# Block 0's two norms from one set of statistics, table loads of constants as a stage of their own, and another place for ScalarE's table load in the planner

### Which function is being tuned?

```python
def _layernorm(x, axis=-1, eps=1e-05):
    m = jnp.mean(x, axis=axis, keepdims=True)
    v = jnp.var(x, axis=axis, keepdims=True)
    return (x - m) / jnp.sqrt(v + eps)

def _ln(x, w, b):
    m = x.mean(-1, keepdims=True)
    v = ((x - m) ** 2).mean(-1, keepdims=True)
    return (x - m) * jax.lax.rsqrt(v + 1e-06) * w + b

# attention stack on h = _layernorm(x), x is (2, 1024, 128), 16 heads of 8
for l in range(4):
    xn = _ln(h, ln1_w[l], ln1_b[l])
    h = h + _attn(xn, ...)          # causal, relative positions, softmax over 1024 keys
    fn = _ln(h, ln2_w[l], ln2_b[l])
    h = h + gelu_exact(fn @ W1[l].T + b1[l]) @ W2[l].T + b2[l]
x = x + h
# then a mixture of 8 experts and a shared one on _layernorm(x), top 2, tanh gelu
x = x + moe(_layernorm(x))
```

### Which lines change?

- Block 0's statistics are taken once, from x itself. From the variance v two roots are worked out together, of v + 1e-5 and of v(1 + 1e-6) + 1e-5 * 1e-6, and both norms are a centring of x: one into `a_centred` (for the projection), one in place into `h`. The centring into `h` is a stage of its own (`x_centre`).
- SyncE's stage `first` ends with the load of `rot`; the rest of x and the constant tables are a new stage, `table`, and only what reads them comes after it in the planner. `first` has a length of 3300 ns with 900 ns to landing (8000 before), and `squares` of layer 0 comes after it.
- The planner adds a table load of ScalarE (1283 ns) to the end of a stage that changes the table, no longer to the time at which the stage can start.

```diff
@@ -211,7 +211,7 @@
 ACT_PAIRS, DVE_BANKS = 2, 3
 BANKS_OF = {"act": ACT_PAIRS, "dve": DVE_BANKS}
 TO_READER, TO_ARRAY, TO_OTHER, NEW_SHAPE, NEW_TABLE = 260, 160, 70, 95, 1283
-LANDING = {"shift": 2000, "store": 3300, "load": 4000}
+LANDING = {"first": 900, "shift": 2000, "store": 3300, "load": 4000}
 SLACK = {"pe": 200, "act": 300, "dve": 300, "pool": 300, "sp": 300}
 
 
@@ -274,10 +274,14 @@
     def full(name, ns, bank, *after):
         add("pe", name, ns, *after, bank=bank, shape="full")
 
-    add("sp", ("first",), 8000)
+    add("sp", ("first",), 3300)
+    add("sp", ("table",), 9300, ("sp", ("first",)))
     for b, (t0, n) in enumerate(BLOCKS):
-        add("dve", ("x", b), n * 720 + 2000, ("sp", ("first",)), b and ("dve", ("x", b - 1)),
-            b and ("dve", ("a", 0, "centre")))
+        if b == 0:
+            add("dve", ("x", b), n * 410 + 2500, ("sp", ("first",)))
+            add("dve", ("x_centre",), n * 310, ("dve", ("a", 0, "centre")))
+        else:
+            add("dve", ("x", b), n * 720 + 2000, ("sp", ("table",)), ("dve", ("x", 1) if b == 2 else ("x_centre",)))
     for name in (("rot",), ("shift", 0), ("wd", 0), ("late",), ("wa", 1), ("wd", 1)):
         add("sp", name, 300, ("sp", ("load", 0, 1)))
     for l in range(2, L):
@@ -303,17 +307,18 @@
     in_turn = k and ("pe", ("a", before, "v"))
     selected = own and ("dve", ("a", k, "select"))
 
-    add("dve", ("a", k, "stats"), n * 410 + 360 + 1500 * a_short(k),
-        ("dve", ("d", k - NB, "down") if k >= NB else ("x", 2 if k else 0)),
-        k and (a_centred_by(before), ("a", before, "centre")))
+    if k:
+        add("dve", ("a", k, "stats"), n * 410 + 360 + 1500 * a_short(k),
+            ("dve", ("d", k - NB, "down") if k >= NB else ("x", 2)), (a_centred_by(before), ("a", before, "centre")))
     if k % NB == 0:
-        add("dve", ("a", k, "squares"), 1300, k and ("dve", ("a", k - NB, "scale")), l and ("sp", ("wa", l)))
+        add("dve", ("a", k, "squares"), 1300, k and ("dve", ("a", k - NB, "scale")),
+            ("sp", ("wa", l) if l else ("first",)))
         full(("a", k, "scale"), 100, "dve", ("dve", ("a", k, "squares")), in_turn)
         add("dve", ("a", k, "scale"), 1800)
     if not a_short(k):
         add("pool", ("a", k, "newton"), NEWTON * 4 * 280, ("dve", ("a", k, "stats")))
     add(a_centred_by(k), ("a", k, "centre"), n * (400 if a_centred_by(k) == "dve" else 800),
-        ("dve", ("a", k, "stats")) if a_short(k) else ("pool", ("a", k, "newton")),
+        ("dve", ("x", 0) if k == 0 else ("a", k, "stats")) if a_short(k) else ("pool", ("a", k, "newton")),
         k and ("pe", ("a", before, "turn")))
     full(("a", k, "turn"), n * 224, "act", (a_centred_by(k), ("a", k, "centre")), in_turn)
     add("act", ("a", k, "turn"), 350 + 0.84 * width, before >= REGULAR and ("dve", ("a", before, "select")))
@@ -361,7 +366,7 @@
         if not half:
             diag = k < REGULAR and k0 + columns == (tiles_of(k)[qt] + 1) * P
             add("pe", ("max", q, i), in_rows(len(heads) * columns) + 10 + diag * (10 + in_rows(P * len(heads))),
-                i == 0 and ("sp", load_of(k, s)), last and ("pe", (*last[:2], last[2] - 1 if last[2] % 2 else last[2])),
+                i == 0 and ("sp", load_of(k, s)), q == i == 0 and ("sp", ("table",)), last and ("pe", (*last[:2], last[2] - 1 if last[2] % 2 else last[2])),
                 bank="dve", shape="rows")
         masked, merges = k >= REGULAR and k0 == HALF * slot_of(k), two_chunks(k) and i == len(items) - 1
         add("dve", ("max", q, i), 105 + 1.04 * columns * len(heads) + 170 * masked + 260 * merges, last and ("dve", last),
@@ -404,6 +409,7 @@
     add("act", ("d", k, "context"), 260 + 0.84 * width, ("sp", ("wd", l)))
     full(("d", k, "out"), n * 224, "dve", ("act", ("d", k, "context")))
     add("pool", ("d", k, "row1"), 200 + 2.1 * width, ("sp", ("wd", l)), k and ("pool", ("d", before, "row1")),
+        k == 0 and ("dve", ("x_centre",)),
         (a_centred_by(k), ("a", k, "centre")) if k < REGULAR else ("dve", ("a", REGULAR + 2 * slot_of(k), "select")))
     add("dve", ("d", k, "out"), 160 + 1.04 * width, ("pool", ("d", k, "row1")))
     add("dve", ("d", k, "stats"), n * 410 + 360 + 1500 * short, ("dve", ("d", k, "out")),
@@ -497,8 +503,6 @@
                 at = max(at, reader.end + TO_ARRAY)
         if engine == "pe" and shape != stage.shape:
             at += NEW_SHAPE
-        if stage.table and table != stage.table:
-            at += NEW_TABLE
         return at
 
     filled = set()
@@ -514,7 +518,7 @@
                     choice = at, stage
         at, stage = choice
         engine = stage.engine
-        stage.end = free[engine] = at + stage.ns
+        stage.end = free[engine] = at + stage.ns + NEW_TABLE * (stage.table not in (None, table))
         orders[engine].append(stage.name)
         waiting[engine].remove(stage)
         shape = stage.shape if engine == "pe" else shape
@@ -750,11 +754,15 @@
                 dve.wait_ge(chain, at + 2)
                 nc.vector.scalar_tensor_tensor(r, w, 1.5, r, ALU.add, ALU.mult).then_inc(chain, 1)
 
-        def centre(ops, dst, src, moments, root, i):
-            return ops.tensor_scalar(dst, src, moments[:, i, 0:1], root[:, 1, i:i + 1], ALU.subtract, ALU.mult)
-
-
-        LN_X = sum(ln_ops(n, True) + n for _, n in BLOCKS)
+        def centre(ops, dst, src, moments, root, i, mean=None):
+            mean = i if mean is None else mean
+            return ops.tensor_scalar(dst, src, moments[:, mean, 0:1], root[:, 1, i:i + 1], ALU.subtract, ALU.mult)
+
+
+
+
+        LN_FIRST = 2 * BLOCKS[0][1] + 3 + 3 * NEWTON
+        LN_X = LN_FIRST + BLOCKS[0][1] + sum(ln_ops(n, True) + n for _, n in BLOCKS[1:])
 
         def bank_of(*use):
 
@@ -793,6 +801,12 @@
         def a_centre(eng, ops, k):
 
             tiles = block_tiles(k)
+            if k == 0:
+                eng.wait_ge(ln_x, LN_FIRST)
+                for i in range(len(tiles)):
+                    last = centre(ops, a_centred[:, i, :], h[:, i, :], a_moments, a_root, len(tiles) + i, i)
+                last.then_inc(a_normed, 1)
+                return
             eng.wait_ge(ln_a, A_LN[k] + ln_ops(len(tiles), a_short(k)))
             if k > 0:
 
@@ -1134,6 +1148,8 @@
             if name == "row1":
                 pool.wait_ge(wd_in[layer_of(k)], N_WD)
 
+                if k == 0:
+                    pool.wait_ge(ln_x, LN_FIRST + n)
                 if k < REGULAR:
                     pool.wait_ge(a_normed, k + 1)
                 else:
@@ -1539,16 +1555,16 @@
         def first_loads(sp):
             xv = x_d.rearrange("(t p) c -> p t c", p=P)
 
-            def load_x(b):
-                t0, n = BLOCKS[b]
-                sp.dma_start(h[:, t0:t0 + n, :], xv[:, t0:t0 + n, :]).then_inc(x_in[b], 16)
-
-            load_x(0)
+            sp.dma_start(h[:, 0:BLOCKS[0][1], :], xv[:, 0:BLOCKS[0][1], :]).then_inc(x_in[0], 16)
             load_a_weights(sp, 0)
             sp.dma_start(ident[:, :], ident_d).then_inc(ident_in, 16)
             sp.dma_start(rot[:, :, 0:BANK], rot_d[:, :, 0:BANK]).then_inc(rot_in, 16)
-            load_x(1)
-            load_x(2)
+
+        def load_tables(sp):
+            xv = x_d.rearrange("(t p) c -> p t c", p=P)
+            for b in range(1, NB):
+                t0, n = BLOCKS[b]
+                sp.dma_start(h[:, t0:t0 + n, :], xv[:, t0:t0 + n, :]).then_inc(x_in[b], 16)
             for dst, src in ((shift_ident[:, :], shiftid_d), (ident64[:, :, :], ident64_d), (mask_b[:, :, :], maskb_d)):
                 sp.dma_start(dst, src).then_inc(mask_in, 16)
 
@@ -1574,11 +1590,39 @@
         def load_expert(sp, e):
             sp.dma_start(we[:, e, :], we_d[e]).then_inc(we_in, 16)
 
+        def first_statistics(dve):
+
+            n = BLOCKS[0][1]
+            var, root = a_moments[:, 0:n, 1], a_root
+            for i in range(n):
+                nc.vector.bn_stats(a_stat[:, i, :], h[:, i, :]).then_inc(ln_x, 1)
+            dve.wait_ge(ln_x, n)
+            for i in range(n):
+                nc.vector.bn_aggr(a_moments[:, i, :], a_stat[:, i, :]).then_inc(ln_x, 1)
+            dve.wait_ge(ln_x, 2 * n)
+            nc.vector.tensor_scalar(root[:, 0, 0:n], var, EPS_OUT, None, ALU.add).then_inc(ln_x, 1)
+            nc.vector.tensor_scalar(root[:, 0, n:2 * n], var, 1 + EPS_LAYER, EPS_OUT * EPS_LAYER, ALU.mult, ALU.add)\
+              .then_inc(ln_x, 1)
+            dve.wait_ge(ln_x, 2 * n + 2)
+            nc.vector.tensor_scalar(root[:, 1, 0:2 * n].bitcast(I32), root[:, 0, 0:2 * n].bitcast(I32), -0.5,
+                                    float(0x5f3759df), ALU.mult, ALU.add).then_inc(ln_x, 1)
+            short_newton_steps(dve, ln_x, 1 - 2 * n, 2 * n, root)
+
+        def first_centre(dve):
+
+            n = BLOCKS[0][1]
+            dve.wait_ge(ln_x, LN_FIRST)
+            for i in range(n):
+                centre(nc.vector, h[:, i, :], h[:, i, :], a_moments, a_root, i).then_inc(ln_x, 1)
+
```

(5 more changed lines are left out.)

### What did one profiled run look like?

How to read it: one execution, slowest core, us unless ns; L and a number is a source line. 1 busy time by engine, 2 the same in 40 slices (tenths; PEclk the granted TensorE clock), 3 DMA queues, 4 the chain that set the end, 5 groups by cost and what they waited for, 6 DMA issues and landing times.

```text
span 685.0 us, 15692 instructions; the slowest of 8 cores (675.7 to 685.0 us)
## 1 busy us (share of the span) xinstructions
PE 530.6 (77%) x5864; PEld 280.8 (41%) x5864; DVE 466.2 (68%) x1255; ACT 420.2 (61%) x595; POOL 184.6 (27%) x429
## 2 busy tenths in 40 slices
PE   0336877898689998887898878889887559986767
PEld 0123333344235444343344534333344324446657
DVE  6727887888668879868868758896852578913422
ACT  0213566586668798565779558756876426774554
POOL 0242220506404526314502714241042400200000
PEclk9855899999989999998989889996999858996798
DMA  7386202010331302300231112300000320000000
GB/s 155 95 204 179 84 15 62 2 33 1 90 83 33 87 3 75 101 33 2 86 87 33 44 45 75 87 1 32 2 3 0 89 68 24 4 2 0 1 5 4
DMA packets 33087, 34.70 MB, mean 51 GB/s; under 512 B 8125, under 2 KB 27366, under 8 KB 32598
## 3 DMA queue, kind: packets, MB, share of 16 engines
q1 hardware_dynamic: 33014, 33.71, 18.6%
HBM read 23.20 MB, written 10.29 MB: 49 GB/s over the span
## 4 chain that ended last, share of the span: by engine, by line
PE 50%; DVE 16%; ACT 10%; issue 8%; DMA 7%; POOL 5%; SPq 3%; ACTq 0%; DVEq 0%; POOLq 0%
PE bank_pv L1316 13%; PE dve_bank L1179 9%; PE act_pair L1267 6%; DVE top L1211 6%; ACT probs L1291 5%; PE act_pair L1087 4%; PE dve_bank L1082 4%; PE act_pair L1451 3%; PE dve_bank L1457 2%; DMA k_scratch<-split_k 2%; DMA q_stack<-neg_top 2%; PE dve_bank L1186 2%; DMA k_first<-k_scratch 1%; ACT work L1490 1%; ACT inner L1109 1%
## 5 line engine op out<-in xcount | busy, mean ns | idle before, releaser
L1211 DVE TENSOR_REDUCE top<-dve_bank 128x1 f32<-128x512 f32 (+2 forms) x496 | 293.0, 633 | 73.2 <-PE dve_bank L1186 41.5
L1291 ACT ACTIVATE probs<-act_pair,powers 128x1024 f32<-128x1024 f32 (+2 forms) x288 | 267.7, 971 | 78.7 <-PE act_pair L1267 58.4
L1316 PE MATMUL bank_pv<-probs,values 128*9 128x256 f32 (+2 forms) x2304 | 153.2, 363 | 3.1 <-POOL probs L1297 1.8
L1297 POOL TENSOR_SCALAR_AFFINE_SELECT probs<-probs 128x512 f32<-128x512 f32 x96 | 60.5, 639 | 220.5 <-ACT probs L1291 220.4
L1179 PE MATMUL dve_bank<-k_first,q_stack 56*128 56x512 f16 (+3 forms) x416 | 76.4, 380 | 32.4 <-DVE top L1211 19.1
L1267 PE MATMUL act_pair<-q_stack,k_first 58*128 58x256 f16 (+3 forms) x704 | 73.2, 287 | 18.1 <-DMA q_stack<-neg_top 12.8
L1316 PEld LDWEIGHTS bank_pv<-probs,values 128*9 128x9 f32 x2304 | 46.4, 90 | 53.6 <-issue 26.9
L1179 PEld LDWEIGHTS dve_bank<-k_first,q_stack 56*128 56x128 f16 x416 | 21.3, 96 | 84.7 <-DVE top L1211 44.6
L1267 PEld LDWEIGHTS act_pair<-q_stack,k_first 58*128 58x128 f16 x704 | 26.5, 97 | 54.3 <-DMA q_stack<-neg_top 16.9
L1087 PE MATMUL act_pair<-d_t,w 128*128 128x256 f32 (+2 forms) x88 | 36.9, 526 | 3.4 <-ACT d_t L1099 2.7
L1082 PE MATMUL dve_bank<-w,inner 128*128 128x128 f32 x208 | 27.7, 291 | 13.9 <-ACT inner L1109 12.1
(11 more groups left out here) (156 smaller groups left out, 755.9 us busy)
## 6 DMA issues: line engine op xcount, KB each, us to landing
we<-in_we SPq DMA_DIRECT2D x9, 512.0 KB, 4.2
q_scratch<-split_q SPq DMA_DIRECT2D x11, 256.0 KB, 2.9
q_stack<-q_scratch SPq DMA_DIRECT2D x12, 224.0 KB
k_scratch<-split_k SPq DMA_DIRECT2D x8, 256.0 KB, 3.1
w<-in_wd SPq DMA_DIRECT2D x8, 256.0 KB, 4.3
k_scratch<-split_k SPq DMA_DIRECT2D x16, 128.0 KB, 2.0
q_stack<-q_scratch SPq DMA_DIRECT2D x4, 448.0 KB
k_first<-k_scratch SPq DMA_DIRECT2D x6, 256.0 KB
```

What stands on the lines that cost most here:

```text
L1211: nc.vector.reduce_max(dst[:, half * HM + heads[0]:half * HM + heads[0] + len(heads), qt], bank_of("max", q, i)[:, 0:len(heads) * n].rearr ...
L1291: nc.scalar.activation(dst, src, ACT.Exp, scale=powers[:, layer_of(k) % 2, 4:5]).then_inc(act_took, 1)
L1297: nc.gpsimd.affine_select(out=tile, in_=tile, compare_op=ALU.is_ge, fill=0.0, base=0, pattern=[[0, G], [1, P]], channel_multiplier=-1).the ...
L1316: last = nc.tensor.matmul(bank_pv[q % len(bank_pv)][32 * g:32 * g + V_COLS, first + lo:first + hi], values[:, par, x, s * G + g, :], probs ...
```

### How long did it take before?

| | |
|---|---|
| measured, median of 3 runs | 689.04 us (688.84 to 692.81) |
| the profiled execution's own time | 686.69 us |
| its span on the slowest core | 685.0 us (cores: 675.7 to 685.0) |
| mean granted TensorE clock, by core | 0.884 to 0.892 |
| PE busy | 530.6 us, 77% |
| DVE (VectorE) busy | 466.2 us, 68% |
| ACT (ScalarE) busy | 420.2 us, 61% |
| POOL (GpSimd) busy | 184.6 us, 27% |
| chain that ended last, by engine | PE 50%, DVE 16%, ACT 10%, issue 8%, DMA 7%, POOL 5%, SP's queue 3% |
| table loads ahead of gelu (L1109) | 10 of 1283 ns, for 11 gelus |
| table loads ahead of the exponential of scores (L1291) | 8 of 1283 ns |

### Did it help?

New time over old: 0.9388, so faster.

| | before | after |
|---|---|---|
| measured, median | 689.04 us (3 runs, 688.84 to 692.81) | 648.21 us (4 runs, 646.45 to 650.55) |
| ratio to before | | 0.9388, 95% interval 0.9351 to 0.9426 |
| span of the profiled execution, slowest core | 685.0 us | 644.7 us |
| mean granted TensorE clock, by core | 0.884 to 0.892 | 0.912 to 0.925 |
| PE / DVE / ACT / POOL busy, us | 530.6 / 466.2 / 420.2 / 184.6 | 519.2 / 457.1 / 420.8 / 183.8 |

Each kernel is compared with executions of the kernel before that were made beside it (medians 689.04, 690.08 and 689.47 us), and medians and ratios leave out four disturbed executions (three of the kernel before, of 696.5, 715.59 and 718.37 us, and one of 710.04 us of the new start with the old rule); with the one of 715.59 us the first median would be 690.92 us.

A forecast was written before the change was run, and what follows sets the result against it. The prediction took the kernel as one serial chain until about 31 us, with nothing to hide it. From 689.0 us it took 7 for the earlier start and nothing for shifted orders: about 682 us, range 675 to 689.

The forecast's parts named there:

- the other orders: Orders of all engines, expected to shift with the planner change; priced at nothing, with a spread of 4 us either way.
- ScalarE's busy time: Gelu table loads on ScalarE: nearly all gelus already pay a pair, so busy time moves at most one pair, 2.6 us.
- The start: Block 0's serial chain: second norm dropped, x centred later, x ahead of the weights' squares; about 7 us less.
- up to 8 us: Gain at the first eviction of q, from 22.42 us to near 14.5 us; about 7 us of it survive crowded queues.
- the serial start ends at about 31 us: Until about 31 us the kernel is one serial chain, so time taken out there should move everything behind it.
- the dropped norm: Block 0's second norm on VectorE: statistics and Newton steps 3.5 us, centring of x moved 1.11 us, 4.6 us off chain.
- The way to the other side: Main loop: prompt gelus push exponentials, eleven pauses of about 1.3 us, to 694 us; slower by over 1% had chance 0.10.

### Why was the prediction wrong?

The prediction had 682 us (675 to 689) and got the direction; the measured 648.21 us lies far outside.

**The main cause.** It is the planner's new rule, by which gelus no longer stand ready behind exponentials. The planner used to add ScalarE's table load, 1283 ns, to the time at which a gelu could start. Its choice among ready stages looks only 300 ns past the earliest start, so a gelu was passed over as long as anything else on ScalarE could start within 1283 - 300 = 983 ns of it. From the last of its input to its start the eleven gelus waited 101.2 us in sum, eight of them behind 2 to 15 exponentials; with the load counted into the length they wait 15.1 us. A block's next layer, and at the end the experts, cannot begin without its gelu. With this one rule put into the kernel before, and nothing else, it took 667.92 us against 690.08 us (22.2 us); with the changed start already there, the same rule took the time from 684.60 to 648.21 us (36.4 us). With all the orders of the changed kernel and the old start it took 655.41 us against 689.47 us, which is 34.1 of the 41 us.

That the rule is the cause is shown by these runs. How the waits add up to the time is not: the sum of waits is no price. With the rule used for the shared layers (steps 0 to 8) and not used for them, the rest being the same, the waits fell from 90.7 to 20.9 us and the time from 677.05 to 667.92 us with the old start, and from 115.8 to 21.5 us and from 684.60 to 659.40 us with the new one. A fall of 70 us was worth 9.1 us and one of 94 us 25.2 us.

**The step that failed: the other orders were priced at nothing, with a spread of 4 us.** I had read the gelu's table load at 148.01 us behind exponentials, and wrote that the load "no longer holds the gelu back", but priced only ScalarE's busy time. That part was right: 26 loads against 24, 2 x 1.283 = 2.6 us. The term put at nothing measured 22.2 us with the old start and 36.4 us with the new one. The cost was not in busy time but in the delay of the stage that a layer hangs on, and it was there to be read: in the kernel before the input of the first gelu was complete at 140.37 us and the gelu ran at 149.31 us.

**Sub-point: the tail.** The most exactly isolated piece is the gelu of step 9, the first of the two own tiles of the last layer. With the rule used from there on only, the kernel before took 677.05 us (13.0 us less); with the old rule from there on only, the changed kernel took 11.2 us more (659.40 us). The gelu then goes ahead of the last six exponentials, and the experts of the first tile go ahead of the second tile's context and inner stages; the runs do not separate the two. The section behind the last exponential of scores went from 73.6 to 55.2 us. Two windows that hold all but the first 0.05 us of it:

```profile
611.50:685.00 73.50, 51.21 (x337) 46.86 (x337) 21.00 (x95) 34.77 (x96) 0.45 (x1) 0.79 0.01 2
589.50:644.70 55.20, 41.92 (x329) 38.71 (x328) 17.79 (x79) 33.60 (x95) 0.45 (x1) 0.97 0.01 3
```

(Start and end, length, busy time of TensorE, its weight loads, VectorE, ScalarE and GpSimd with their instructions, granted clock, DMA share and GB/s; the kernel before and the changed one.) TensorE is busy 51.2 us in it before and 41.9 us after, at a granted clock of 0.79 and 0.97. So about half of the 18.3 us are waits of TensorE that went, 9.0 us. The other 9.3 us are not all the same products at a higher clock: TensorE was busy with the experts' 288 products for 41.4 us before and 37.9 us after, which is 3.5 us, while the product behind the gelus has 16 matmuls in the section before (4.1 us) and 8 after (1.1 us), because half of them went ahead of it.

**The start: right in mechanism.** The statistics of x were taken before the squares of the weights, as forecast, and the centred tiles were complete at 9.44 us (forecast 9.2 us). The first eviction of q was forecast near 14.5 us and came at 13.79 us (22.42 us before). The forecast's own rows give 9.2 + (22.42 - 18.14) = 13.5 us, so its "up to 8 us" was low by about one; measured were 8.6 us, and 10.5 us at the first reduction of maxima. That the serial start ends at about 31 us was misread: in the kernel before the first product of scores ran at 40.53 us. What an early start is worth at the end is set by the orders. The forecast was 7 us for the dropped norm and the earlier x together: under the old rule they brought 5.5 us (684.60 us), and 19.7 us under the new one (667.92 and 648.21 us), so no single figure fits. The dropped norm alone brought 4.9 us in the orders of before and 7.2 us in those of the changed kernel (655.41 and 648.21 us); that this 7.2 us stands so near the forecast 7 us is chance, as it holds no earlier x. Under the old rule a start that was 9.1 us ahead at the first maxima had shrunk to 5.5 us, with the first two gelus waiting 22.0 and 27.0 us behind 18 and 14 exponentials.

**The way to the other side** was that prompt gelus would hold up the exponentials. It exists and is smaller: doing the gelu of step 9 early lengthened the stretch of exponentials by 7.6 us, against 18.6 us won behind it. For the gelus of the shared layers the net is a gain: with them prompt, that stretch is 25.5 us shorter with the new start (576.7 and 551.2 us) and 9.3 us shorter with the old one (578.9 and 569.6 us).

**More table loads, less time.** The Trainium skill, "ScalarE: Activation LUTs", Rules for kernel authors, has: "Group by table-set; do all of one set before switching". Here the kernel with more switches is the faster one, since a gelu held back behind exponentials held up a layer; the measurement decides, for a kernel whose ScalarE is 61 to 65% busy. The Trainium skill, "ScalarE: Activation LUTs", What ACT_TABLE_LOAD costs, gives about 1283 ns for a load and 1380 ns for a drain; the traces agree on the 1283 ns, but the gelu starts 1.31 us behind the end of the last eviction (128.85 to 130.16 us), so no drain of that length shows here.

**What stays open.** With the old start, the rule alone gives 22.2 us and all the new orders 34.1 us. Of the 12 us between them, 5.3 us are there at the first maxima already (40.80 and 35.52 us), from x going ahead of the squares. This lead has shrunk to 2.7 us by the gelu of step 5 and is 15.1 us at that of step 7; between them the planner without the early start left one gelu behind 7 exponentials. Whether a planner that knows of the earlier start makes a better list, or only drew one, was not tried, and so it is not shown why the rule and the start are worth about 13 us more together (41 us) than the rule (22.2 us) and the planned start (5.5 us) are apart.

### What carries over to other kernels?

In a list scheduler that looks only a short way past the earliest start, try a switching cost in the length of its stage. Put into its start time it was here a reason to pass the stage over while almost anything else was ready, and the stage passed over was the one that a whole layer hangs on. When a change touches a planner, read for every stage that it treats anew how long it stands ready before it runs (last input to start) and what hangs on it, not how busy its engine is. And take an earlier start for gained only when the marks further on show it: here 9.1 us at the first maxima were 5.5 us at the end, and later stages waited longer. A sum of waits says where to look and not what there is to gain.

### What was new about the hardware?

The granted clock followed the waits. In the section behind the last exponential it was 0.79, 0.79, 0.79 and 0.81 in the four kernels in which the gelu of step 9 ran behind all exponentials, and 0.92, 0.92, 0.92 and 0.97 in the four in which it ran among them. In the first group TensorE was idle for 22.3 us of 73.5 (the kernel before), in the second for 13.3 us of 55.2 (the changed kernel), and the same 288 products of the experts took 3.5 us less there (41.4 and 37.9 us). The last four kernels have the same order of work in this section and two different clocks, so the clock of one execution is not fixed by the order alone.

A change of ScalarE's table took 1.31 us from the end of the eviction to the start of the gelu, all but 0.03 us of it the load itself.
